# A four-layer graph network on one core: bias products of twelve rows, LSTM pieces rounded ahead of copies, stream zero ahead in the prologue, and a nesting tile ahead of the second scores

## The chip, the cores and the metric

The kernel runs on one core of a Trainium2 chip. The metric is the device time of one execution in microseconds; smaller is better. Engines: TensorE (PE: matmul; PEld: its weight loads), VectorE (DVE), ScalarE (ACT), GpSimd (POOL), SyncE (SP, which issues the DMAs).

## The reference, cut to what matters

x is [16, 512, 128], adj [512, 512]. Each of four layers takes h = relu(layernorm(x)) and adds its result to x. The first is a graph ODE with eight Euler steps; the second attention masked by adj; the third two linear layers with batch norms. The change to biases and pieces lies in the fourth, the change of the tile in the first two, which run together.

```python
def _L0_gnn_ref(...):                      # layer 0: 8 steps of
    ax = jnp.einsum('nm,bmd->bnd', adj_mx, h)
    f = alph * 0.5 * (ax - h) + h @ w_eff - h + x0
...
def _L1_gnn_ref(...):                      # layer 1
    scores = jnp.einsum('bnd,bmd->bnm', h, h) * graph[None, :, :]
    scores = jnp.where(scores == 0.0, NEG, scores)
    attention = jax.nn.softmax(scores, axis=2)
    return jnp.einsum('bnm,bmd->bnd', attention, h) + b
...
def _L3_gnn_ref(x, adj, Wg0, bg0, Wg1, bg1, Wih, Whh, bih, bhh):   # layer 3
    h = jax.nn.relu(jnp.einsum('ts,bsh->bth', adj, x @ Wg0 + bg0))
    h = jax.nn.relu(jnp.einsum('ts,bsh->bth', adj, h @ Wg1 + bg1))
    for p in range(1, MAX_SKIP + 1):
        nw = Tv // p
        wins = h[:, :nw * p, :].reshape(Bv * nw, p, Hd)
        last = _lstm_last(Wih[p - 1], Whh[p - 1], bih[p - 1], bhh[p - 1], wins)
        idx = jnp.arange(nw) * p + (p - 1)
        h = h.at[:, idx, :].set(last.reshape(Bv, nw, Hd))
    return h
```

In layer 3, adj times (x Wg + bg) is adj times x Wg plus the row sums of adj times bg: a bias of rank one, which the kernel adds by matmul.

## The kernel before

Products keep fp32's precision by splitting each operand into a rounded half (`_hi`, type fp32r, written by ACT) and the rest (`_lo`, subtracted by DVE): one product is three matmuls, hi·hi, hi·lo and lo·hi (`split_matmul`, L42 to L44). All of x stays in SBUF as X. Each engine runs its own program, written by hand in order, with semaphores between them; an engine goes on only when the instruction at its head may start. So the order of the work is the order in which each engine's program is written.

**phase_a** runs layers 0 and 1 over eight pairs of batches, one pair apart: turn i does layer 0 of pair i and layer 1 of pair i - 1. The eight Euler steps are a polynomial in adj, summed by nesting: `horner(i, stage, nts)` multiplies adj into a sum of terms, four tiles (nt) per stage, each tile four split products of 256 columns (12 matmuls). Layer 1 has two batches; `score(j, b)` is four split products of 512 columns into four banks, which the transposes of the first batch's probabilities (`probs_transposes(j, 0)`) fill before. A bank comes free when ACT has rounded it and DVE has subtracted the rest (L941, `probs_t_lo`). PE's turn has, one after the other, the probabilities' transposes of batch 0, the scores of batch 1, and the four tiles of nesting stage 0. This happens in seven turns; the first has no layer 1, the last no layer 0.

**phase_b** is layer 2. In its second half, DVE prepares layer 3's weights and biases in pieces (`extra(j)`), one behind each of the batch norm's statistics (L1419), while PE multiplies in fp32. The two biases become full tiles of 128 x 512 here, `bias`, split into hi and lo.

**phase_c** is layer 3: two streams s0 and s1, each with a pair of batches, over four turns (GROUPS). s0 uses the PSUM banks a, s1 the banks b. The prologue transposes the batch norm's result Y2 (`y_transposes`) and adds it to X (`x2`), takes layer norm statistics of the first pairs and splits them (`split_input`), convolves each batch with adj (`conv_input`), rounds and splits the result (`agg` on ACT and on DVE), and multiplies by Wg0 (`by_rows`). A turn then has `conv_h1`, `by_features`, and eleven LSTM units per stream in the order (s0, 0), (s1, 0), (s0, 1), and so on (ORDER); a unit is a step of one of the four LSTMs: units 0 and 1 for p = 1, 2 and 3 for p = 2, 4 to 6 for p = 3, 7 to 10 for p = 4. ACT applies sigmoid or tanh to each gate's bank, DVE forms the cell (`lstm_cell`), ACT its tanh, DVE h with its two halves (`lstm_h`). A first unit of an LSTM has no FORGET gate, and in four of these (FILL: s0 units 2 and 4, s1 units 4 and 7) the FORGET bank is lent to the next turn's `conv_input`: PE fills it ahead of the unit, ACT rounds it (`agg_hi`) and DVE subtracts (`agg_lo`, semaphore `drained`) before PE may take the FORGET gate of the next unit into it. Behind units 2 and 3 of each stream, ACT copies the even positions' halves into `by_class` (`copy_evens`). At the end of the units come `by_rows` for the next turn, `whole_h` (DVE adds the halves), the transposes of the result (`out_rows_of`) and its sum into X, which SP stores.

Both `by_rows` and `by_features` put the bias into a bank by two matmuls of 512 columns with an identity (`add_bias`, L1750 and L1751), four times per turn each.

## Time and profile before

| | |
|---|---|
| median of 3 runs | 1119.89 us (1119.88 to 1120.32) |
| the profiled execution, its own time | 1120.0 us |
| its span, first to last instruction | 1118.0 us |
| PE busy | 1017.4 us, 91% of the span |
| DVE busy | 874.2 us, 78% |
| ACT busy | 595.4 us, 53% |
| granted clock of PE, mean | 0.977 of 2.4 GHz |

The median and the span differ by what lies around the first and the last instruction. PE's busy time is modelled from pipelined matmuls, so a busy PE is not a PE at its peak; where PE waits, the row of the next matmul names in brackets the idle time before it and what released it. Rough places on the time axis: phase_a to about 540 us, phase_b to 657, phase_c's prologue to 700, its turns from 700, 805, 910 and 1015 us to the end.

### The profile page before, as it was taken

The numbers are of one execution on the slowest core, as the hardware profiler recorded it, in microseconds if no ns is written. First come the engines' busy times: TensorE is split into PE (matmuls) and PEld (weight loads), VectorE is DVE, ScalarE is ACT, GpSimd is POOL, SyncE is SP. The second block draws the span as 40 slices with busy tenths as digits, with TensorE's granted clock in tenths as the row PEclk, the third lists the DMA queues.
The fourth block names the chain that finished last, engine by engine and source line by source line (L and its number), as shares of the span: only waits on it lengthen the run. The fifth ranks groups of instructions, "written<-read, shape, count | busy, mean of one in ns | idle before, by whom it ended". The sixth has DMA issues, their size and how long they took to land. (4 is left out here: it accounts for less than half of the span.)

```text
span 1118.0 us, 17466 instructions
## 1 busy us (share of the span) xinstructions
PE 1017.4 (91%) x5709; PEld 884.9 (79%) x5709; DVE 874.2 (78%) x2285; ACT 595.4 (53%) x1190; POOL 84.9 (8%) x98
## 2 busy tenths in 40 slices
PE   5898999999999999986899878989998998999886
PEld 4687888898888888874687557869976996898685
DVE  6846888888888887879897876578877877686877
ACT  2325353535353544444355853766576658663863
POOL 0002020202020201011000011000100010000000
PEclk9999999999999999998899989999999999999998
DMA  7000000000000000000200100000000010001001
GB/s 197 1 11 1 1 1 1 1 0 0 0 0 0 0 0 1 0 0 1 67 1 0 11 1 1 1 1 1 14 26 1 1 39 0 1 1 38 1 1 38
DMA packets 27560, 12.80 MB, mean 11 GB/s; under 512 B 7152, under 2 KB 26480, under 8 KB 27504
## 3 DMA queue, kind: packets, MB, share of 16 engines
q1 hardware_dynamic: 27504, 12.09, 4.3%
q8 instruction: 31, 0.51, 0.2%
q14 instruction: 25, 0.20, 0.1%
HBM read 7.89 MB, written 4.19 MB: 11 GB/s over the span
## 5 line engine op out<-in xcount | busy, mean ns | idle before, releaser
L767 ACT ACTIVATE Y<-Y,neg_max 128x512 f32<-128x512 f32 x64 | 46.0, 719 | 96.1 <-DVE neg_max L958 95.8
L1649 ACT ACTIVATE Y<-bank_a,gate_bias 128x512 f32<-128x512 f32 (+2 forms) x156 | 76.1, 566 | 30.3 <-PE bank_a L1786 30.0
L1649 ACT ACTIVATE Y<-bank_b,gate_bias 128x512 f32<-128x512 f32 (+2 forms) x156 | 75.9, 565 | 13.4 <-PE bank_b L1786 12.9
L1655 ACT ACTIVATE Y<-s_c 128x512 f32<-128x512 f32 (+2 forms) x88 | 45.5, 517 | 62.7 <-DVE s_c L1920 45.8
L169 POOL TENSOR_TENSOR ln_rstd<-ln_var,pow_half 128x8 f32<-128x8 f32 (+1 forms) x24 | 39.4, 1641 | 473.1 <-DVE ln_var L163 473.1
L42 PE MATMUL bank_a<-R_hi,x_t_hi 128*128 128x384 f32 x192 | 65.0, 339 | 0.0
L43 PE MATMUL bank_a<-R_lo,x_t_hi 128*128 128x384 f32 x192 | 65.0, 339 | 0.0
L44 PE MATMUL bank_a<-R_hi,x_t_lo 128*128 128x384 f32 x192 | 65.0, 338 | 0.0
L177 ACT ACTIVATE Y<-X,ln_shift,ln_rstd 128x128 f32 (+1 forms) x128 | 51.0, 484 | 15.4 <-POOL ln_shift L171 15.4
L596 PE MATMUL bank_b<-ident,Y 128*128 128x128 f32 x320 | 45.8, 279 | 9.7 <-ACT Y L767 7.1
L740 ACT ACTIVATE x_t_hi<-bank_a 128x512 fp32r<-128x512 f32 x48 | 26.8, 589 | 49.7 <-PE bank_a L596 31.5
L1940 DVE TENSOR_TENSOR Y<-Y 128x258 f32<-128x258 f32 (+3 forms) x88 | 48.3, 549 | 3.0
L1938 DVE TENSOR_TENSOR s_h_hi<-Y 128x512 fp32r<-128x512 f32 (+2 forms) x64 | 35.1, 548 | 19.8 <-ACT Y L1655 17.9
L596 PEld LDWEIGHTS bank_b<-ident,Y 128*128 128x128 f32 x320 | 38.2, 144 | 12.5 <-ACT Y L767 7.5
L755 ACT ACTIVATE probs_t_hi<-bank_b 128x512 fp32r<-128x512 f32 x48 | 27.0, 600 | 33.2 <-PE bank_b L596 33.2
L958 DVE CUSTOM_DVE_ANT_0 Y<-Y 128x512 f32<-128x512 f32 x64 | 42.5, 683 | 0.0
L154 DVE BATCH_NORM_STATS2 ln_stats<-X 128x6 f32 (+1 forms) x192 | 39.3, 277 | 1.2 <-DVE X L932 0.6
L1914 DVE TENSOR_TENSOR Y<-Y 128x258 f32<-128x258 f32 (+2 forms) x48 | 23.9, 498 | 18.1 <-ACT Y L1649 17.9
L42 PE MATMUL bank_a<-x_t_hi,at_hi 128*128 128x256 f32 x128 | 36.7, 287 | 0.9 <-DVE x_t_lo L918 0.9
L42 PE MATMUL bank_a<-x_hi,at_hi 128*128 128x256 f32 x128 | 36.0, 281 | 1.1 <-DVE x_lo L918 1.1
L42 PEld LDWEIGHTS bank_a<-R_hi,x_t_hi 128*128 128x128 f32 x192 | 36.0, 188 | 0.7
L43 PEld LDWEIGHTS bank_a<-R_lo,x_t_hi 128*128 128x128 f32 x192 | 36.0, 188 | 0.7
(434 smaller groups left out, 3465.2 us busy)
## 6 DMA issues: line engine op xcount, KB each, us to landing
X<-in_x_dram SPq DMA_DIRECT2D x16, 256.0 KB, 4.7
out_dram<-X SPq DMA_DIRECT2D x16, 256.0 KB, 2.5
adj_rows<-in_adj_dram SPq DMA_DIRECT2D x1, 1024.0 KB, 6.0
Y<-in_L_gnn_Whh_dram SPq DMA_DIRECT2D x1, 768.0 KB, 8.2
w_raw<-in_L_gnn_W_dram SPq DMA_DIRECT2D x2, 128.0 KB, 2.1
wg_raw<-in_L_gnn_Wg_dram SPq DMA_DIRECT2D x2, 64.0 KB, 1.9
bg_raw<-in_L_gnn_bg_dram SPq DMA_DIRECT2D x2, 64.0 KB, 2.8
w_raw<-in_L_gnn_w_dram SPq DMA_DIRECT2D x1, 64.0 KB, 5.5
```

The source lines that it names most:

```text
L42: pe.matmul(out, w.hi, x.hi, start=start, stop=False, skip_group_check=shared)
L43: pe.matmul(out, w.hi, x.lo, start=False, stop=False, skip_group_check=shared)
L44: return pe.matmul(out, w.lo, x.hi, start=False, stop=stop, skip_group_check=shared)
L154: last = dve.bn_stats(self.stats[:, t, :], self.tile(X, pair, k, b))
L169: pool.tensor_tensor(rstd, self.var[:, :], pow_half[:, :], ALU.pow).then_inc(self.has_rstd, 1)
L177: last = act.activation(self.rows[:, k, b, :], self.tile(X, pair, k, b), ACT.Identity, bias=self.of_tile(self.shift, n, t), scale=self.of_ ...
L596: last = pe.transpose(bank[:, k * P:(k + 1) * P], tile, ident[:, :])
L767: act.activation(probs[:, nt, :], scores[:, nt, :], ACT.Exp, bias=neg_max[:, b, nt:nt + 1], scale=-1.0, accum_out=row_sum[:, b, nt:nt + 1] ...
L958: dve.tensor_tensor_reduce(scores[:, nt, :], scores[:, nt, :], probs[:, nt, :], -1.0, 3.0e38, ALU.add, ALU.min, neg_max[:, b, nt:nt + 1]). ...
L1649: act.activation(dst, src, ACT.Tanh if g == CELL else ACT.Sigmoid, bias=gate_bias[:, p - 1, g:g + 1]).then_inc(s.gates_read, 1)
L1655: act.activation(dst, src, ACT.Tanh).then_inc(s.has_tc, 1)
L1940: dve.tensor_tensor(tc, tc, o, ALU.mult).then_inc(s.has_h, 1)
```

## The change

It has five parts.

1. **Nesting tile.** In phase_a PE does tile 0 of nesting stage 0 between the transposes of batch 0's probabilities and the scores of batch 1; tiles 1 to 3 stay behind the scores. No other engine's order changes there.
2. **Biases.** The row sums and the bias vector are each split, and their three products for the four row tiles are laid along 12 partitions, so that one matmul of 12 rows (by_rows), or of 3 rows (by_features), with 512 columns adds a bias. DVE prepares this in `extra`, up to piece 13 instead of 10, mostly on 12 partitions; `extra` is now called behind the last four statistics too. PE's four products with diagonal tiles there take an all-ones tile in place of the bias vector's rows.
3. **Pieces.** ACT rounds a filled piece directly behind the unit's tanh; the hi copies of both streams follow s1's unit 2. DVE subtracts the piece in `lstm_h` behind the product of tc and o, ahead of the other stream's cell and of h's low half. PE takes the FORGET gate's x products last where the piece may still hold the bank (`held`), first in other second steps.
4. **Prologue.** ACT normalises eight batches of Y2 instead of ten ahead of s0's rounding. DVE finishes s0's normalisation and low half before s1's statistics. PE convolves both batches of s0 and does `by_rows(s0)` ahead of s1's second batch, with s1's first convolution behind s0's second. ACT rounds by_rows' results of s0 between the pieces of s1. 16 warming matmuls in place of 24.
5. The relu of turn 0 moves with this from the turn into ACT's prologue.

```diff
@@ phase_a, PE's turn
                     if one:
                         probs_transposes(j, 0)
+                    if zero:
+                        horner(i, 0, (0,))
+                    if one:
                         score(j, 1)
                     if zero:
-                        horner(i, 0, range(KT))
+                        horner(i, 0, (1, 2, 3))
@@ phase_b, DVE's extra(j)
                         if j == W - 1:
-                            for k in range(KT):
-                                last = dve.tensor_scalar(bias_full[:, 0, k * D:(k + 1) * D], bg_raw[:, 0, :], rows_sum[:, k:k + 1],
-                                                         None, ALU.mult)
...
                         if j == W + 2:
                             dve.wait_ge(has_bias, 3)
-                            dve.tensor_tensor(bias.lo[:, :, :], bias_full[:, :, :], as_f32(bias.hi[:, :, :]), ALU.subtract)
+                            dve.tensor_tensor(sums_lo[:, :], sums_full[:, :], as_f32(sums_hi[:, :]), ALU.subtract)
+                            dve.tensor_scalar(sums_part[:, :], as_f32(sums_hi[:, :]), masks[:, 7:8], None, ALU.mult)
+                            dve.scalar_tensor_tensor(biases[:, :, :], as_f32(bg_lo[:, :, :]), masks[:, KT + 1:KT + 2], bg_part[:, :, :],
+                                                     ALU.mult, ALU.add).then_inc(has_bias, 1)
                         if j == W + 3:
-                            dve.tensor_copy(l3["ones_diag"][:, :], ident[:, :])
+                            dve.wait_ge(has_bias, 4)
+                            dve.scalar_tensor_tensor(sums[:, :], as_f32(sums_lo[:, :]), masks[:, KT + 2:KT + 3], sums_part[:, :],
+                                                     ALU.mult, ALU.add)
+                            for k in range(KT):
+                                last = dve.tensor_scalar(l3["bias_by_tile"][:, k * D:(k + 1) * D], as_f32(biases[:, 0, :]), masks[:, k:k + 1], None, ALU.mult)
+                            last.then_inc(has_bias, 1)
...
@@ phase_c, PE
                 def add_bias(bank, n):
 
-                    pe.matmul(bank[:, :], ones_diag[:, :], bias.hi[:, n, :], start=True, stop=False, skip_group_check=True)
-                    pe.matmul(bank[:, :], ones_diag[:, :], bias.lo[:, n, :], start=False, stop=False, skip_group_check=True)
+                    part, whole = (sums_by_tile[:, :], bias_by_tile[:, :]) if n == 0 else (biases[0:3, 1, :], sums[0:3, :])
+                    pe.matmul(bank[:, :], part, whole, start=True, stop=False, skip_group_check=True)
...
-                    for g in gates_of(t):
+                    held = ahead and (s.number, n - 1) in FILL
+                    for g in sorted(gates_of(t), key=lambda g: g == FORGET and (1 if held else -1 if t == 1 else 0)):
@@ phase_c, ACT's turn
                     for s, n in ORDER:
                         lstm_step(s, u, n)
-                        if n == 2:
-                            copy_evens(s, u, hi_of)
+                        if ahead and (s.number, n) in FILL:
+                            agg(s, u + 1, AGG_0, 0, (FILL[s.number, n],))
+                        if n == 2 and s is s1:
+                            copy_evens(s0, u, hi_of)
+                            copy_evens(s1, u, hi_of)
                         if n == 3:
                             copy_evens(s, u, lo_of)
-                        if ahead and (s.number, n) in FILL:
-                            agg(s, u + 1, AGG_0, 0, (FILL[s.number, n],))
@@ phase_c, DVE's lstm_h
                     dve.tensor_tensor(tc, tc, o, ALU.mult).then_inc(s.has_h, 1)
+                    if piece is not None:
+                        agg(s, u + 1, AGG_0, 0, (piece,))
                     if between:
                         lstm_cell(between[0], u, between[1])
@@ phase_c, ACT's prologue
-                norm_y(range(0, 10))
+                norm_y(range(0, 8))
                 split_input(streams[0], 0)
-                norm_y(range(10, 12))
+                norm_y(range(8, 12))
                 split_input(streams[1], 0)
                 norm_y(range(12, B))
...
@@ phase_c, PE's prologue
                 y_transposes(range(0, Y_HEAD))
-                keep_warm(pe, bank_a[3], ident, 24)
+                keep_warm(pe, bank_a[3], ident, 16)
                 conv_input(s0, 0, 0)
-                y_transposes(range(5, 7))
-                conv_input(s1, 0, 0)
-                y_transposes(range(7, 9))
+                y_transposes(range(5, 8))
                 pe.wait_ge(s0.drained, 1)
                 conv_input(s0, 0, 1)
-                y_transposes(range(9, 11))
+                y_transposes(range(8, 10))
+                conv_input(s1, 0, 0)
+                by_rows(s0, 0)
                 pe.wait_ge(s1.drained, 1)
                 conv_input(s1, 0, 1)
-                y_transposes(range(11, 13))
-                by_rows(s0, 0)
-                y_transposes(range(13, 14))
+                y_transposes(range(10, 14))
                 by_rows(s1, 0)
```

How the rows move, at three places. The first is PE in a turn's unit 3 of s0 (banks a0 to a3 hold INPUT, FORGET, CELL and OUTPUT; `s0_h` is the unit's input, `s0_drained` says that the piece in a1 is split). Before:

```order
L42 MATMUL bank_a0<-s0_h_hi,ah_t_hi 128x512 [waits s0_gates_read]
L43 MATMUL bank_a0<-s0_h_lo,ah_t_hi 128x512
L44 MATMUL bank_a0<-s0_h_hi,ah_t_lo 128x512
L42 MATMUL bank_a2<-s0_h_hi,ah_t_hi 128x512 [waits s0_gates_read]
L43 MATMUL bank_a2<-s0_h_lo,ah_t_hi 128x512
L44 MATMUL bank_a2<-s0_h_hi,ah_t_lo 128x512
L42 MATMUL bank_a1<-s0_h_hi,ah_t_hi 128x512 [waits s0_drained]
L43 MATMUL bank_a1<-s0_h_lo,ah_t_hi 128x512
L44 MATMUL bank_a1<-s0_h_hi,ah_t_lo 128x512
L42 MATMUL bank_a3<-s0_h_hi,ah_t_hi 128x512 [waits s0_gates_read]
L43 MATMUL bank_a3<-s0_h_lo,ah_t_hi 128x512
L44 MATMUL bank_a3<-s0_h_hi,ah_t_lo 128x512
```

and now:

```order
L43 MATMUL bank_a0<-s0_h_hi,ah_t_hi 128x512 [waits s0_gates_read]
L44 MATMUL bank_a0<-s0_h_lo,ah_t_hi 128x512
L45 MATMUL bank_a0<-s0_h_hi,ah_t_lo 128x512
L43 MATMUL bank_a2<-s0_h_hi,ah_t_hi 128x512 [waits s0_gates_read]
L44 MATMUL bank_a2<-s0_h_lo,ah_t_hi 128x512
L45 MATMUL bank_a2<-s0_h_hi,ah_t_lo 128x512
L43 MATMUL bank_a3<-s0_h_hi,ah_t_hi 128x512 [waits s0_gates_read]
L44 MATMUL bank_a3<-s0_h_lo,ah_t_hi 128x512
L45 MATMUL bank_a3<-s0_h_hi,ah_t_lo 128x512
L43 MATMUL bank_a1<-s0_h_hi,ah_t_hi 128x512 [waits s0_drained]
L44 MATMUL bank_a1<-s0_h_lo,ah_t_hi 128x512
L45 MATMUL bank_a1<-s0_h_hi,ah_t_lo 128x512
```

The three products of OUTPUT's bank (a3) stand ahead of those of FORGET's (a1), which wait for the piece.

The second is ACT at unit 2 of both streams (`s0_c` is the cell whose tanh is taken, `s0_agg_hi` the piece, `by_class` the copies). Before:

```order
L1655 ACTIVATE Y2<-s0_c 128x512 [waits s0_has_c]
L1660 ACTIVATE s0_by_class_hi<-s0_h_hi 128x86x6 [waits s0_has_h_full,s0_h_lo]
L1628 ACTIVATE s0_agg_hi<-bank_a1 128x512 [waits s0_filled]
L1649 ACTIVATE Y2<-bank_b0,gate_bias 128x512 [waits s1_gates_full,s1_has_h]
L1649 ACTIVATE Y2<-bank_b2,gate_bias 128x512 [waits s1_gates_full]
L1649 ACTIVATE Y2<-bank_b3,gate_bias 128x512 [waits s1_gates_full]
L1655 ACTIVATE Y2<-s1_c 128x512 [waits s1_has_c]
L1660 ACTIVATE s1_by_class_hi<-s1_h_hi 128x86x6 [waits s1_has_h_full,s1_h_lo]
```

and now:

```order
L1694 ACTIVATE Y2<-s0_c 128x512 [waits s0_has_c]
L1667 ACTIVATE s0_agg_hi<-bank_a1 128x512 [waits s0_filled]
L1688 ACTIVATE Y2<-bank_b0,gate_bias 128x512 [waits s1_gates_full,s1_has_h]
L1688 ACTIVATE Y2<-bank_b2,gate_bias 128x512 [waits s1_gates_full]
L1688 ACTIVATE Y2<-bank_b3,gate_bias 128x512 [waits s1_gates_full]
L1694 ACTIVATE Y2<-s1_c 128x512 [waits s1_has_c]
L1699 ACTIVATE s0_by_class_hi<-s0_h_hi 128x86x6 [waits s0_has_h_full,s0_h_lo]
L1699 ACTIVATE s1_by_class_hi<-s1_h_hi 128x86x6 [waits s1_has_h_full,s1_h_lo]
```

The piece stands directly behind s0's tanh, and both copies stand behind s1's.

The third is DVE in the prologue (`X<-bank` is a sum into X, `s0_f_lo` the low half of s0's input). Before:

```order
L154 BN_STATS s1_ln3_stats<-X 128x6 [waits x2_done]
L154 BN_STATS s1_ln3_stats<-X 128x6 x7
L159 BN_AGGR s1_ln3_mv<-s1_ln3_stats 128x2 [waits s1_ln3_has_stats]
L159 BN_AGGR s1_ln3_mv<-s1_ln3_stats 128x2 x7
L162 TENSOR_SCALAR s1_ln3_neg_mean<-s1_ln3_mv 128x8 [waits s1_ln3_has_mv]
L163 TENSOR_SCALAR s1_ln3_var<-s1_ln3_mv 128x8
L186 TENSOR_SCALAR Y2<-X,s0_ln3_rstd,s0_ln3_shift 128x128 [waits s0_ln3_has_shift]
L186 TENSOR_SCALAR Y2<-X,s0_ln3_rstd,s0_ln3_shift 128x128 x7
L1888 SCALAR_TENSOR_TENSOR s0_f_lo<-Y2,s0_f_hi 128x1024 [waits s0_f_hi]
L186 TENSOR_SCALAR Y2<-X,s1_ln3_rstd,s1_ln3_shift 128x128 [waits s1_ln3_has_shift]
L186 TENSOR_SCALAR Y2<-X,s1_ln3_rstd,s1_ln3_shift 128x128 x7
L1888 SCALAR_TENSOR_TENSOR s1_f_lo<-Y2,s1_f_hi 128x1024 [waits s1_f_hi]
```

and now:

```order
L2075 TENSOR_TENSOR X<-bank_a0,X 128x4x128 [waits yt_filled]
L1932 SCALAR_TENSOR_TENSOR s0_f_lo<-Y2,s0_f_hi 128x1024 [waits s0_f_hi,x2_done]
L156 BN_STATS s1_ln3_stats<-X 128x6 x8
L161 BN_AGGR s1_ln3_mv<-s1_ln3_stats 128x2 [waits s1_ln3_has_stats]
L161 BN_AGGR s1_ln3_mv<-s1_ln3_stats 128x2 x7
L164 TENSOR_SCALAR s1_ln3_neg_mean<-s1_ln3_mv 128x8 [waits s1_ln3_has_mv]
L165 TENSOR_SCALAR s1_ln3_var<-s1_ln3_mv 128x8
L2075 TENSOR_TENSOR X<-bank_b0,X 128x4x128 [waits yt_filled]
L188 TENSOR_SCALAR Y2<-X,s1_ln3_rstd,s1_ln3_shift 128x128 [waits s1_ln3_has_shift]
L188 TENSOR_SCALAR Y2<-X,s1_ln3_rstd,s1_ln3_shift 128x128 x7
L2075 TENSOR_TENSOR X<-bank_a0,X 128x4x128 [waits yt_filled]
L1932 SCALAR_TENSOR_TENSOR s1_f_lo<-Y2,s1_f_hi 128x1024 [waits s1_f_hi]
```

The low half of s0 stands ahead of s1's statistics, and two sums into X stand between those and s1's low half.

## Rows read from the trace of the kernel before

**Rows 1.** PE's waits from 60 to 470 us: total, times, longest (us).

```profile
PE bank_b L42 <- DVE probs_t_lo L941: 6.9, 7, 1.1
```

**Rows 2.** Timeline of one turn of phase_a: start, length (us), engine, line, operation, [idle before].

```profile
297.29 1.42 DVE L918 TENSOR_TENSOR x_lo<-Y,x_hi 128x256 fp32r<-128x256 f32 x4
...
299.43 0.50 PE L42 MATMUL bank_b<-h_t_hi 128*128 128x512 f32 x1 [0.97 <-DVE probs_t_lo L941]
...
302.29 0.28 PE L42 MATMUL bank_a<-x_hi,at_hi 128*128 128x256 f32 x1
```

**Rows 3.** PE's waits from 805 to 910 us, turn 1 of phase_c.

```profile
PE bank_a L42 <- DVE s_agg_lo L1895: 5.0, 2, 3.5
PE bank_b L42 <- DVE s_agg_lo L1895: 0.5, 1, 0.5
```

**Rows 4.** Timeline of turn 1, units 2 and 3 of s0.

```profile
838.99 1.18 ACT L1660 ACTIVATE s_by_class_hi<-s_h_hi 128x516 fp32r<-128x516 f32 x1
...
839.84 0.69 DVE L1940 TENSOR_TENSOR Y<-Y 128x512 f32<-128x512 f32 x1
839.95 0.64 ACT L1628 ACTIVATE s_agg_hi<-bank_a 128x512 fp32r<-128x512 f32 x1
...
842.97 0.68 DVE L1895 TENSOR_TENSOR s_agg_lo<-bank_a,s_agg_hi 128x512 fp32r<-128x512 f32 x1
...
843.71 0.51 PE L42 MATMUL bank_a<-s_h_hi,ah_t_hi 128*128 128x512 f32 x1 [3.48 <-DVE s_agg_lo L1895]
...
847.10 2.42 ACT L1649 ACTIVATE Y<-bank_a,gate_bias 128x512 f32<-128x512 f32 x4 [2.92 <-PE bank_a L1786]
```

**Rows 5.** Busy times behind unit 2 in turns 1 and 2; clock third from the end.

```profile
844.00:848.00 4.00, 4.00 (x19) 3.21 (x19) 1.64 (x3) 1.08 (x3) 0.00 (x0) 1.00 0.00 0
948.00:952.00 4.00, 4.00 (x12) 3.15 (x12) 1.63 (x3) 0.17 (x1) 0.00 (x0) 0.61 0.00 0
```

**Rows 6.** The chain that ended last: the first output transposes of turns 0 to 2.

```profile
805.69 0.90 PE bank_a L1823 x8
...
909.73 0.89 PE bank_a L1823 x8
...
1014.81 0.90 PE bank_a L1823 x8
```

**Rows 7.** Timeline of turn 2's head, at by_features of s1.

```profile
925.63 0.69 DVE L1895 TENSOR_TENSOR s_agg_lo<-bank_b,s_agg_hi 128x512 fp32r<-128x512 f32 x1 [2.08 <-ACT s_agg_hi L1628]
...
925.95 0.39 PE L1750 MATMUL bank_b<-bias_hi,ones_diag 128*128 128x512 f32 x1
926.18 0.40 PE L1751 MATMUL bank_b<-bias_lo,ones_diag 128*128 128x512 f32 x1
```

**Rows 8.** Timeline of turn 1's tail: s1's sum of halves, and the output transposes.

```profile
908.29 2.02 DVE L1950 TENSOR_TENSOR Y<-s_by_class_hi,s_by_class_lo 128x1032 f32<-128x1032 f32 x1
...
910.46 1.04 PE L1823 MATMUL bank_b<-ident,Y 128*128 128x128 f32 x8
```

**Rows 9.** Timeline of phase_c's prologue, DVE, ACT and PE.

```profile
666.39 1.64 DVE L154 BATCH_NORM_STATS2 s_ln_stats<-X 128x6 f32<-128x128 f32 x8
...
669.01 2.13 DVE L186 TENSOR_SCALAR Y<-X,s_ln_rstd,s_ln_shift 128x128 f32<-128x128 f32 x8
672.26 1.23 DVE L1888 SCALAR_TENSOR_TENSOR s_f_lo<-Y,s_f_hi 128x1024 fp32r<-128x1024 f32 x1 [1.12 <-ACT s_f_hi L1611]
...
676.54 2.92 ACT L1697 ACTIVATE Y<-Y,bn 128x512 f32<-128x512 f32 x4
679.37 0.58 ACT L1628 ACTIVATE s_agg_hi<-bank_a 128x512 fp32r<-128x512 f32 x1
...
682.44 0.48 PE L42 MATMUL bank_a<-at_hi,s_f_hi 128*128 128x512 f32 x1
...
700.54 0.48 PE L42 MATMUL bank_a<-at_hi,s_h_hi 128*128 128x512 f32 x1
```

**Rows 10.** PE's waits from 640 to 700 us: the transposes of Y2.

```profile
PE bank_a L1857 <- DVE X L2031: 1.9, 2, 1.4
```

More of the change, by code:

```diff
@@ L20 @@
 PAIR = 2
+BIAS_ROWS = 12
 class Split:
@@ L112, in build @@
                 l3 = dict(wih_t=ah_t, whh_t=m1[:, 0:SKIP - 1, :], wg=m1[:, SKIP - 1, 0:2 * D].view("p (l d) -> p l d", l=2),
-                          gate_bias=sb(late, "gate_bias", [P, SKIP, GATES]), bias=sb_split(late, "bias", [P, 2, N]),
-                          ones_diag=sb(late, "ones_diag", [P, P], F32R))
+                          gate_bias=sb(late, "gate_bias", [P, SKIP, GATES]), sums=sb(late, "sums", [BIAS_ROWS, N], F32R),
+                          biases=sb(late, "biases", [BIAS_ROWS, 2, D], F32R), sums_by_tile=sb(late, "sums_by_tile", [BIAS_ROWS, P], F32R),
+                          bias_by_tile=sb(late, "bias_by_tile", [BIAS_ROWS, N], F32R))
                 phase_b(nc, sb, sb_split, sem, passed, bank_a, bank_b, X, ident, pow_half, ah_t, Y2, bn2, ln2, layer2, l3, rows_sum,
@@ L1322, in phase_b @@
             diag_rows = sb(tmp, "diag_rows", [P, KT, P])
-            bias_full = sb(tmp, "bias_full", [P, 2, N])
+            all_ones = sb(tmp, "all_ones", [P, P])
+            masks = sb(tmp, "masks", [BIAS_ROWS, 9])
+            sums_full = sb(tmp, "sums_full", [BIAS_ROWS, N])
+            sums_hi, sums_lo = sb(tmp, "sums_hi", [BIAS_ROWS, N], F32R), sb(tmp, "sums_lo", [BIAS_ROWS, N], F32R)
+            bg_hi, bg_lo = sb(tmp, "bg_hi", [BIAS_ROWS, 2, D], F32R), sb(tmp, "bg_lo", [BIAS_ROWS, 2, D], F32R)
+            sums_part = sb(tmp, "sums_part", [BIAS_ROWS, N])
+            bg_part = sb(tmp, "bg_part", [BIAS_ROWS, 2, D])
+            tile_part = sb(tmp, "tile_part", [BIAS_ROWS, KT, P])
             bih_col = sb(tmp, "bih_col", [P, SKIP, GATES])
             bhh_col = sb(tmp, "bhh_col", [P, SKIP, GATES])
-            wg, bias = l3["wg"], l3["bias"]
+            wg, sums, biases = l3["wg"], l3["sums"], l3["biases"]
             params_in, has_wg, has_bias = sem("l3_params_in"), sem("l3_has_wg"), sem("l3_has_bias")
@@ L1450, in extra @@
                         if j == W:
+                            dve.wait_ge(has_bias, 1)
+                            dve.tensor_tensor(masks[:, 7:8], masks[:, KT:KT + 1], masks[:, KT + 1:KT + 2], ALU.add)
+                            dve.tensor_tensor(masks[:, 8:9], masks[:, KT:KT + 1], masks[:, KT + 2:KT + 3], ALU.add)
+                            dve.tensor_tensor(bg_lo[:, :, :], bg_raw[rows, :, :], as_f32(bg_hi[:, :, :]), ALU.subtract)
                             dve.wait_ge(bias_filled, 1)
-                            dve.tensor_copy(bias_full[:, 1, :], bank_b[0][:, :]).then_inc(has_bias, 1)
+                            dve.tensor_copy(sums_full[:, :], bank_b[0][rows, :]).then_inc(has_bias, 1)
@@ new lines, in extra @@
+                            dve.scalar_tensor_tensor(sums[:, :], as_f32(sums_lo[:, :]), masks[:, KT + 2:KT + 3], sums_part[:, :],
[3 more added lines that the diff above has]
+                            last.then_inc(has_bias, 1)
+                        if j == W + 4:
+                            dve.wait_ge(has_bias, 5)
+                            for k in range(KT):
+                                last = dve.tensor_scalar(tile_part[:, k, :], as_f32(sums[:, k * P:(k + 1) * P]), masks[:, k:k + 1], None, ALU.mult)
+                            last.then_inc(has_bias, 1)
@@ L1474, in _ @@
                         product_stats(j)
+                        extra(j)
                     dve.wait_ge(y_stats, Y * PAIRS + B)
@@ L1507, in phase_c @@
         wih_t, whh_t, wg = l3["wih_t"], l3["whh_t"], l3["wg"]
-        gate_bias, bias, ones_diag = l3["gate_bias"], l3["bias"], l3["ones_diag"]
+        gate_bias, sums, biases = l3["gate_bias"], l3["sums"], l3["biases"]
+        sums_by_tile, bias_by_tile = l3["sums_by_tile"], l3["bias_by_tile"]
         has_y, y_filled, x2_done = sem("has_y"), sem("yt_filled"), sem("x2_done")
@@ L1663, in turn @@
                 def turn(u, ahead):
-                    for s in streams:
-                        relu(s, u, 0, lambda b: s.h1.hi[:, b, :, :].rearrange("p k d -> p (k d)"))
+                    if u > 0:
+                        for s in streams:
+                            relu(s, u, 0, lambda b: s.h1.hi[:, b, :, :].rearrange("p k d -> p (k d)"))
                     s0, s1 = streams
@@ L1806, in lstm_step @@
                             pe.wait_ge(s.gates_read, READS * u + before[users[-1]] + gates_of(UNITS[users[-1]][1]).index(g) + 1)
-                        if ahead and g == FORGET and (s.number, n - 1) in FILL:
+                        if held and g == FORGET:
                             pe.wait_ge(s.drained, 4 * (u + 1) + FILL[s.number, n - 1] + 1)
@@ L1920, in lstm_cell, with lstm_h @@
                     dve.tensor_tensor(c, c, s.gates[:, CELL, 0:width], ALU.add).then_inc(s.has_c, 1)
-                def lstm_h(s, u, n, between=None):
+                def lstm_h(s, u, n, between=None, piece=None):
                     unit = UNITS[n]
@@ L2014, in turn @@
                             early = following
-                        lstm_h(s, u, n, early)
-                        if ahead and (s.number, n) in FILL:
-                            agg(s, u + 1, AGG_0, 0, (FILL[s.number, n],))
+                        lstm_h(s, u, n, early, FILL.get((s.number, n)) if ahead else None)
                         if n == UN - 1:
```

53 lines of the change are left out of this document (35 added, 18 removed).

## The prediction

> **What bounds the kernel now.** I read first the busy shares of the page: TensorE (PE) is busy 91% of the span, so a change is worth what it takes out of PE's idle time, or out of PE's own work wherever PE is what the next step waits for. Then PE's waits, stretch by stretch. Between 60 and 470 us (layers 0 and 1, phase_a) PE waits for nearly one thing: seven times, 6.9 us in all, for the VectorE (DVE) subtraction that frees a bank of the attention probabilities [rows 1]. In the LSTM layer (phase_c, from about 657 us) a turn waits twice for `s_agg_lo` on stream 0, 5.0 us together, the longer wait 3.5 us, and shortly once more on stream 1 [rows 3]; the turns before and after the one shown have the same two waits, the last turn, which fills nothing ahead, has neither. Last I read the timeline around these waits and at the start of phase_c.
>
> **The nesting tile ahead of the second scores (phase_a, seven turns).** In the turn shown, PE idles 0.97 us and starts the second scores at 299.43; the split halves that the nesting tile needs (`x_lo`, four pieces from 297.29, 1.42 us) are all there by 298.7, and PE is free from 298.46 [rows 2]. The scores, twelve products of 512 columns, last until the first nesting tile starts at 302.29, 2.86 us [rows 2]; a nesting tile is twelve products of 256 columns, half of that, 1.43 us: longer than the gap. Put into it, the tile fills the gap whole, the scores start some 0.4 us later, and everything behind is up to 0.97 us earlier. DVE does not hold that back: it comes to the second nesting tile's sum before the tile is done today, and this tile now ends sooner. I take 6.5 of the 6.9 us and leave 0.05 a turn for one more change between short and long products: **-6.5 us** (bounds 0 and -6.9).
>
> **Pieces rounded ahead of copies (turns 0 to 2).** At unit 2 of stream 0, ScalarE (ACT) first copies the even classes from 838.99 and only then rounds the filled piece at 839.95; DVE subtracts at 842.97, behind the other stream's cell and the low half of h; PE, which has done the x products of two gates, stands idle 3.48 us until 843.71; ACT's gates follow at 847.10 [rows 4]. After the change, ACT rounds at 838.99 and is done by 839.65. DVE has the product of tc and o at 839.84, then the piece at once: 840.45 to 841.1. PE first does the x products of the OUTPUT gate (three of 0.23 us), so it is busy until about 840.8 and takes FORGET at 841.2. It is then 2.5 us earlier with 0.7 us less to do: 3.2 us. What could be late next is ACT: both copies (0.96 us each) now follow the other stream's tanh and end near 844.4, and the four gates of unit 3 start there in place of 847.10; PE's part would be ready at 843.9. So ACT gains 2.7, half a microsecond less than PE; walked on through units 3 to 5, no product of PE has to wait for that. The second wait (the rest of the 5.0, 1.5 us, unit 5 of stream 0) goes whole: OUTPUT's x products fill 0.5 us of it, and the piece is subtracted ahead of a cell and a low half that took about 1.2. The third, on stream 1 [rows 3], I count at 0.3. Per turn 3.2 + 1.5 + 0.3 = 5.0, times three: **-15.0 us** (bounds -7.5, where half of it moves into the next wait, and -16).
>
> **The clock behind that gap.** At 948 to 952 us, behind the gap of turn 2, the granted clock is 0.61, on its way to and from the lower level of 1.2 GHz; at 844 to 848, in turn 1, it is 1.00 [rows 5]. Turn 0 falls as turn 2 does. The turn with the fall is longer: from the transposes at 909.73 to those at 1014.81 are 105.08 us, against 104.04 from 805.69 [rows 6]. Without the gap turns 0 and 2 gain this 1.04 us each: **-2.1 us** (bounds 0 and -2.1). The Trainium skill (TensorE: Matmul & The Clock Gate, HAM oscillation) says that waits between bursts of products put the clock back down, so that each burst starts slow; by that, turn 1 would pay as well and -3.1 be gained. Turn 1's 1.00 disagrees.
>
> **One bias product in place of two.** A product of 512 columns follows the next after 0.23 us (925.95 and 926.18 [rows 7]). Sixteen of the 32 that go lie at the turns' heads (by_features). The two of stream 0 bring the last convolution 0.46 us forward. The two of stream 1 bring nothing: the low half of its second piece ends at 925.63 + 0.69 = 926.32, and today the bias products at 925.95 and 926.18 cover that [rows 7]; without them PE waits. With the few tenths that ACT gains, 0.5 us a head, four heads: **-2.0 us** (bounds 0, and -3.7 if all sixteen count). The twelve at the tails of turns 0 to 2 (by_rows) I cost at nothing: stream 1's output transposes start at 910.46, right behind DVE's sum of the halves, 908.29 + 2.02 [rows 8]; PE would reach that wait 0.9 us earlier and stay there. The last four are in the prologue's walk below. No row shows a product of 12 or of 3 rows; the nearest, with 128 rows and the same columns, is the one I use. The same page of the Trainium skill (Back-to-back issue gap) gives about 131 ns for products of 512 columns in a stream with weight loads; by it the heads would be worth about -1.1. The 0.23 us disagree.
>
> **Preparing the biases (phase_b).** DVE's extra pieces grow by some 2 us until piece 11 (two subtractions or scalings of 512 columns and eight of 128 more, on 12 partitions). PE, at its fp32 products, waits for none of them, and DVE stands idle before each of the last four statistics. I take 0 (bounds 0 and +0.5).
>
> **Last turn.** Nothing is filled, but both copies now stand ahead of unit 3's gates where only one did; half of the 0.96 [rows 4] shows: **+0.45 us**.
>
> **Stream zero ahead (prologue).** DVE now finishes stream 0's low half before it starts on stream 1's statistics. From the statistics at 666.39 to the normalisation at 669.01 are 2.62 us, the normalisation takes 2.13, ACT's rounding and DVE's low half 1.12 and 1.23 [rows 9]. Walked with these: stream 0's low half ends at 670.6 in place of 673.5, and PE convolves its first piece until 673.4. Stream 1's statistics end at 673.2, its scales on GpSimd near 675.3, its rows at 677.5, its rounding at 678.5. In ACT's queue four normalisations of Y2 (2.83 us, from 676.54 to 679.37) stand between that and the first piece of stream 0 [rows 9], so this is rounded at 681.4 in place of 679.37, and DVE hands it over at 682.65. PE's next convolution of stream 0 waits for it, idle some 7 us, and starts at 682.65, against 682.44 before [rows 9]. But before, stream 1's first convolution was already done by then; now it comes after. Before, 18.1 us pass from there to the first turn at 700.54 [rows 9]. Add that convolution (12 products, 2.8) and one set of transposes (0.4), take off four bias products (0.9) and the two waits of today (1.9 [rows 10]), add the waits that I find on the new walk (1.7, for sums into X and for stream 1's second piece) and, after so long a gap, a stretch at 1.2 GHz (1.4): 21.6. The first turn starts at 704.3 in place of 700.54: **+3.8 us** (bounds -3, if PE got all of stream 0's lead, and +5).
>
> **Sum.** -6.5 - 15.0 - 2.1 - 2.0 + 0.45 + 3.8 = -21.35. The profiled execution took 1120.0 us, 0.1 above the median of 1119.89: 1120.0 - 21.35 = 1098.65, so about 1098.5 as a median.
>
> **The rivals.**
> *The prologue costs nothing.* If the clock stays up through the gap and the waits after it are absorbed in the first head, the +3.8 goes: 1094.7. For it: turn 1's gap left the clock alone [rows 5]. Against: the order of ACT's queue, which no clock changes. 0.14.
> *The waits move on.* The copies of both streams stand together ahead of unit 3's gates, and each piece delays the low half of h by 0.6 us. If the LSTM units are bound by ACT and DVE there, half of the 15.0 stays: 1106. For it: ACT's first gates come half a microsecond later than PE allows. Against: before the change PE does not wait again in units 6 to 10 but for the short wait on stream 1 [rows 3]. 0.15.
> *The nesting tile gains nothing*, because the later scores delay the second softmax on a DVE that is nearly as busy as PE there: 1105. 0.08.
> *Slower than before:* the granted clock falls in the LSTM stage. If the denser stream of products were held at 1.2 GHz, every microsecond so spent would lose half of one; from about 43 us of it (a tenth of the stage) the 21.35 are gone, and at 60 us the time is 1128. Against it: the low stretches here follow an idle PE, and the gaps shrink. 0.03.
>
> **How the numbers follow.** The forecast as walked, 1096 to 1102, gets 0.60; with 0.14, 0.15, 0.08 and 0.03 that is 1. The range takes in the costless prologue with a little more from the heads at the low end (1093) and the half-moved waits at the high end (1107). Faster by over 0.2%, about what a measurement of this kernel can tell from no change, are all cases but the last, unless several fall together: 0.96; within 0.2%: 0.01; slower: 0.03.
>
> **What would show it.** Right: no wait of PE for `probs_t_lo` before the second scores; PE's wait for `s_agg_lo` down from 5.0 us to under 1 a turn; the clock at 1.00 behind unit 2; turns of 98 to 99 us; stream 1's output transposes still waiting for DVE; PE idle near 7 us in the prologue and the first turn near 697.5 us (704.3 less the 6.5 of phase_a). Wrong: turns of 101 us or more with ACT or DVE named as what PE or the gates wait for, or a first turn that starts before 694 us.

## The result, and the profile after

The changed kernel takes **1116.98 us** (median of 13 runs, 1116.06 to 1118.61) against 1120.69 for the kernel before (13 runs): a ratio of 0.9961, 95% interval 0.9946 to 0.9975. That is 3.7 us less, where the forecast had 21.35 and a range of 1093 to 1107. The profiled execution's span is 1116.4 us (before 1118.0), its mean granted clock 0.957 (before 0.977), and PE is busy 1034.4 us of it, 17 more than before, though the change takes products away.

Three of the predicted steps are there to be read. PE's waits from 60 to 470 us, the view of [rows 1], no longer name `probs_t_lo`; its longest are now:

```profile
PE bank_a L598 <- ACT Y L179: 1.7, 1, 1.7
PE bank_a L43 <- DVE x_lo L923: 1.1, 1, 1.1
```

The waits of turn 1 (807 to 910 us), the view of [rows 3], 5.5 us before:

```profile
PE bank_a L43 <- DVE s_agg_lo L1939: 0.2, 1, 0.2
```

The timeline at units 2 and 3 of stream 0, the view of [rows 4]:

```profile
841.70 0.58 ACT L1667 ACTIVATE s_agg_hi<-bank_a 128x512 fp32r<-128x512 f32 x1
...
843.16 0.68 DVE L1939 TENSOR_TENSOR s_agg_lo<-bank_a,s_agg_hi 128x512 fp32r<-128x512 f32 x1
...
843.90 0.50 PE L43 MATMUL bank_a<-s_h_hi,ah_t_hi 128*128 128x512 f32 x1 [0.25 <-DVE s_agg_lo L1939]
...
845.02 2.18 ACT L1699 ACTIVATE s_by_class_hi<-s_h_hi 128x516 fp32r<-128x516 f32 x2
...
846.97 2.37 ACT L1688 ACTIVATE Y<-bank_a,gate_bias 128x512 f32<-128x512 f32 x4
```

ACT rounds the piece behind the tanh, the copies follow 3.3 us later, and PE idles 0.25 us ahead of FORGET instead of 3.48.

Yet the turns did not come down to 98 to 99 us. The chain that ended last shows the first output transposes of turns 0 to 2, the view of [rows 6]:

```profile
806.70 1.73 PE bank_a L1869 x8
...
909.25 1.73 PE bank_a L1869 x8
...
1011.80 1.73 PE bank_a L1869 x8
```

Two turns are 102.55 us each, and the eight transposes last 1.73 us in place of 0.90. The busy times by stretch (columns as in [rows 5]: PE, PEld, DVE, ACT, POOL, then the granted clock) say why:

```profile
948.00:952.00 4.00, 4.00 (x19) 3.25 (x18) 2.99 (x5) 3.82 (x6) 0.00 (x0) 1.00 0.00 0
798.00:802.00 4.00, 4.00 (x30) 3.36 (x30) 3.45 (x6) 0.94 (x3) 0.00 (x0) 1.00 0.00 0
803.00:808.00 5.00, 5.00 (x22) 4.44 (x22) 3.69 (x7) 1.20 (x2) 1.84 (x2) 0.50 0.00 0
904.00:908.00 4.00, 4.00 (x21) 3.44 (x19) 3.45 (x7) 1.98 (x4) 0.00 (x0) 0.57 0.00 0
1008.00:1012.00 4.00, 4.00 (x17) 3.44 (x17) 3.00 (x3) 0.76 (x2) 0.00 (x0) 0.50 0.00 0
```

Behind unit 2 (948 to 952) the clock is now 1.00, as forecast. But in by_rows, at the end of each of the three turns, it falls to 0.50, the lower level of 1.2 GHz, while PE is busy by its records all the time; in the 15 us ahead of each fall no PE row has an idle time in brackets. Each of the three falls lasts 6.8 us. In the prologue's by_rows the clock falls too (0.50 from 700 to 704 us). In the kernel before, by_rows ran at 1.00:

```profile
804.00:808.00 4.00, 4.00 (x34) 3.79 (x32) 3.96 (x7) 1.12 (x2) 1.48 (x1) 1.00 0.02 6
```

The narrow product itself, in by_features of stream 0 (PE's timeline, then that of its weight loads, PEld):

```profile
817.92 0.49 PE L1796 MATMUL bank_a<-sums,biases 3*128 3x512 f32 x1
818.34 0.50 PE L43 MATMUL bank_a<-s_agg_hi,m_hi 128*128 128x512 f32 x1
...
819.24 0.50 PE L1796 MATMUL bank_a<-sums,biases 3*128 3x512 f32 x1
```

```profile
817.92 0.18 PEld L1796 LDWEIGHTS bank_a<-sums,biases 3*128 3x128 f32 x1 [0.37 <-issue]
818.34 0.19 PEld L43 LDWEIGHTS bank_a<-s_agg_hi,m_hi 128*128 128x128 f32 x1 [0.24 <-issue]
```

From one product to the next, with three others between, are 1.32 us. The product follows the one ahead of it (817.60) after 0.32 us, where full products follow each other after 0.23. The weights of the narrow product are loaded only as it starts, and those of the next only when it is nearly through; among full products a load starts 0.06 to 0.23 us ahead of its product.

Last the prologue on PE, the view of [rows 9]:

```profile
652.97 1.12 PE L1903 MATMUL bank_a<-ident,Y 128*128 128x128 f32 x4 [4.76 <-ACT Y L1738]
...
677.12 0.80 PE L43 MATMUL bank_a<-at_hi,s_f_hi 128*128 128x512 f32 x1 [6.94 <-DVE s_agg_lo L1939]
...
704.48 0.78 PE L43 MATMUL bank_a<-at_hi,s_h_hi 128*128 128x512 f32 x1
```

The idle time of 6.94 us is the 7 of the forecast. But from the first transposes to the first turn are 51.5 us; before, those transposes stood at 658.61 and the first turn at 700.54 [rows 9], 41.9 us. The forecast added 3.8, the trace shows 9.6.

### The profile page after: what moved, and what is told of

It reads as the page before. It is cut to its first block and busy times, and to the rows that moved or that the text cites. A ratio compares the mean times of both kernels' runs of the same rounds, so it can differ in the third digit from the quotient of the medians.

```text
span 1116.4 us, 17387 instructions
## 1 busy us (share of the span) xinstructions
PE 1034.4 (93%) x5661; PEld 893.8 (80%) x5661; DVE 877.3 (79%) x2301; ACT 594.0 (53%) x1190; POOL 84.8 (8%) x98
## 5 line engine op out<-in xcount | busy, mean ns | idle before, releaser
L1688 ACT ACTIVATE Y<-bank_a,gate_bias 128x512 f32<-128x512 f32 (+2 forms) x156 | 75.8, 562 | 11.5 <-PE bank_a L1831 11.2
L598 PE MATMUL bank_a<-ident,Y 128*128 128x128 f32 x192 | 29.9, 288 | 8.4 <-ACT Y L179 5.7
L1257 ACT ACTIVATE Y<-bank_b,b_col 128x512 f32 (+1 forms) x32 | 21.5, 690 | 28.4 <-PE bank_b L45 28.0
```

The source lines that it names most:

```text
L598: last = pe.transpose(bank[:, k * P:(k + 1) * P], tile, ident[:, :])
L1688: act.activation(dst, src, ACT.Tanh if g == CELL else ACT.Sigmoid, bias=gate_bias[:, p - 1, g:g + 1]).then_inc(s.gates_read, 1)
```

## The experiments

The theory after this result: the product of few rows (the narrow product) costs more than the two full ones that it replaces, by its weight loads and by a fall of the clock around it; the other parts do what was forecast. A turn's tail is its last stretch, by_rows and the output transposes; its head the first, with by_features. Unless said otherwise, medians are of 5 or 6 runs, beside runs of the kernel before, whose medians are 1120.5 to 1121.6. In the names below, "tile", "biases", "pieces" and "prologue" are parts 1, 2, 3, and 4 with 5.

### The biases undone, and the biases alone

```diff
@@ add_bias (with the preparation in extra)
-                    part, whole = (sums_by_tile[:, :], bias_by_tile[:, :]) if n == 0 else (biases[0:3, 1, :], sums[0:3, :])
-                    pe.matmul(bank[:, :], part, whole, start=True, stop=False, skip_group_check=True)
+                    pe.matmul(bank[:, :], ones_diag[:, :], bias.hi[:, n, :], start=True, stop=False, skip_group_check=True)
+                    pe.matmul(bank[:, :], ones_diag[:, :], bias.lo[:, n, :], start=False, stop=False, skip_group_check=True)
```

> The changed kernel with part 2 undone: two bias products of 128 rows again, tile, pieces and prologue as changed. Theory (the narrow product costs more than the two it replaces and the clock falls in by_rows because of it): 1117.0 - 3 tails x 3.2 - 4 (prologue's by_rows) - 2 (product and lost weight-load overlap) = about 1101, clock 1.00 in the stretches 800 to 812, 904 to 912, 1004 to 1016, output transposes 0.90 us for eight. Rival A (the clock falls because the earlier pieces and fewer waits make the stretch denser, whatever the bias product): 1115 to 1118, same low stretches. Rival B (the narrow product helps as forecast, the loss is elsewhere): 1119 to 1121.

Measured: 1099.47 us, ratio 0.9812 (0.9799 to 0.9825), and no low clock in any of the three tails. Without part 2 the change is worth 21.6 us.

The second kernel is the kernel before with the same lines turned the other way, and nothing else changed:

> The kernel before with part 2 alone. Theory: slower than before: three tails 2.5 to 3 us each, prologue 2 to 4, heads 1: 1130 to 1134, low clock in by_rows. Rival A (the clock falls only together with the earlier pieces): 1117 to 1120. Rival B (forecast): 1117.

Measured: 1141.11 us, ratio 1.0182 (1.0169 to 1.0195): 20 us slower, more than the theory's 10 to 14. The chain that ended last has the slow transposes at each of the three tails, and turns of 110.45 and 109.40 us where the kernel before has 104.04 and 105.08 [rows 6]:

```profile
814.35 1.73 PE bank_a L1859 x8
...
924.80 1.73 PE bank_a L1859 x8
...
1034.20 1.73 PE bank_a L1859 x8
```

So rival A of both, that the clock falls because the stretch is denser, is out: the pieces are as before here, and PE still waits 5.5 us a turn for `s_agg_lo`.

### The same product, padded with zero rows to 128

```diff
-                           sums_by_tile=sb(late, "sums_by_tile", [BIAS_ROWS, P], F32R),
-                          bias_by_tile=sb(late, "bias_by_tile", [BIAS_ROWS, N], F32R))
+                           sums_by_tile=sb(late, "sums_by_tile", [P, P], F32R),
+                          bias_by_tile=sb(late, "bias_by_tile", [P, N], F32R))
@@ extra, zeros first (and so for the tiles of by_features)
+                                dve.tensor_scalar(l3["bias_by_tile"][:, k * P:(k + 1) * P], ident[:, :], 0.0, None, ALU.mult)
```

> The changed kernel with the one bias product padded with zero rows to 128: same number of products, same result. Theory (the count of rows is what matters): the clock stays up in by_rows and the next weight load is not held: 1098 to 1102, by_features' four products 1.0 us or less. Rival C (what matters is that 512 columns of products less stand in by_rows): the clock falls all the same: 1114 to 1117.

Measured: 1098.63 us, ratio 0.9805 (0.9792 to 0.9817). One product, the same sum, only 116 or 125 rows of zeros more: 18.35 us less. In by_rows and by_features (PE's timeline) the product is now worth 0.23 us to the next one and stands behind no gap:

```profile
790.03 0.39 PE L1802 MATMUL bank_a<-bias_by_tile,sums_by_tile 128*128 128x512 f32 x1
790.26 0.22 PE L43 MATMUL bank_a<-m_hi,s_agg_hi 128*128 128x128 f32 x1
...
808.50 0.39 PE L1802 MATMUL bank_a<-sums_pad,biases_pad 128*128 128x512 f32 x1
808.73 0.39 PE L43 MATMUL bank_a<-s_agg_hi,m_hi 128*128 128x512 f32 x1
```

A tail at full clock, the chain's transposes, and PE's waits from 700 to 1000 us:

```profile
793.00:797.00 4.00, 4.00 (x36) 3.92 (x36) 3.38 (x8) 2.42 (x5) 0.00 (x0) 1.00 0.01 2
```

```profile
798.27 1.09 PE bank_b L1875 x8
896.53 1.09 PE bank_b L1875 x8
994.41 1.09 PE bank_b L1875 x8
```

```profile
PE bank_b L1875 <- DVE Y L2002: 3.0, 3, 1.2
```

The turns are 98.26 and 97.88 us, and stream 1's transposes now wait for DVE, three times 1.0 us: what the forecast expected of the change. From the first product of by_rows to the next turn's first product are 9.1 us (790.03 to 799.12); in the changed kernel it was 12.4 (796.97 to 809.38).

### A full product ahead of each narrow one

```diff
+                    pe.matmul(bank[:, :], at[:, 0, 0:P].hi, at[:, 0, :].hi, start=True, stop=False, skip_group_check=True)
                     pe.matmul(bank[:, :], part, whole, start=True, stop=False, skip_group_check=True)
```

> The changed kernel with one more product of 128 rows and 512 columns ahead of each narrow one; the narrow one overwrites its sum, so the result is the same. Theory with the narrow product as the cause by its own cost: the clock falls still, now and then, and each of 32 products adds 0.23: 1117 to 1124. Rival C (the missing columns): the clock stays up, 1105 to 1110 in spite of 32 x 0.23 more.

Measured: 1119.11 us (12 runs), ratio 0.9982 (0.997 to 0.9995). The chain shows a clean tail twice and a slow one at the third:

```profile
804.42 0.90 PE bank_a L1870 x8
...
905.74 0.90 PE bank_a L1870 x8
...
1011.25 1.73 PE bank_a L1870 x8
```

Putting the missing columns back does not undo the loss, and the padded kernel above lacks the same columns while its tails stay at 1.00: as the cause of the tails' falls, rival C is out. The added products do thin out the falls of the clock (one tail of three, and the prologue), as the theory's "now and then" allowed; what that saves, the 32 added products take back.

### Thirty-two rows, sixty-four rows

The padded kernel with 32 or 64 in place of 128 rows:

```diff
-                           sums_by_tile=sb(late, "sums_by_tile", [P, P], F32R),
+                           sums_by_tile=sb(late, "sums_by_tile", [PAD_ROWS, P], F32R),
```

> The changed kernel with the one bias product padded with zero rows to 32. If the loss goes with how few rows a product has, gradually: between 1098.6 (128 rows) and 1117 (12 rows), nearer to 1117, say 1108 to 1115, clock low in by_rows. If any product short of 128 rows does it: 1115 to 1118, the product begins behind a gap of 0.1 us and lasts 0.49. If only the odd count of 12 or 3 does it: 1098 to 1100.

> The changed kernel with the one bias product padded with zero rows to 64. If any product short of 128 rows waits for its weights and holds up those of the next: 0.49 us each with the gap of 0.1 ahead of it, as at 32 rows, and 1108 to 1112. If the wait needs a count of rows up to 32: 0.23 to the next product, 1098 to 1100. Clock in by_rows by the first: low in one tail or none; by the second: 1.00.

Measured: 1111.52 us with 32 rows (0.9904, 0.9888 to 0.992), 1105.46 with 64 (0.9857, 0.9834 to 0.9881). The rows of the products in by_rows (number, then shortest, middle and longest ns, first and last start) and the stretches of the tails, first of 32 rows:

```profile
L1803 PE MATMUL bank_a<-bias_by_tile,sums_by_tile x8: 490/498/498, 687.4 to 1000.3; 32*128 32x512 f32 x8
```

```profile
804.00:808.00 4.00, 4.00 (x20) 4.00 (x20) 1.73 (x6) 0.66 (x2) 1.04 (x2) 0.50 0.00 0
900.00:904.00 4.00, 4.00 (x30) 3.36 (x29) 3.44 (x6) 0.95 (x4) 0.00 (x0) 1.00 0.02 4
```

and of 64 rows:

```profile
L1803 PE MATMUL bank_a<-bias_by_tile,sums_by_tile x8: 492/492/498, 685.3 to 993.4; 64*128 64x512 f32 x8
```

```profile
795.00:799.00 4.00, 4.00 (x28) 3.25 (x27) 3.37 (x8) 1.76 (x4) 0.00 (x0) 1.00 0.01 2
799.00:803.00 4.00, 4.00 (x33) 3.86 (x33) 4.00 (x7) 0.84 (x2) 1.78 (x2) 1.00 0.00 0
```

With 64 rows the product and the clock of the tails are as the first case expected, but the time is 2.5 us under its 1108 to 1112.

This parts the two costs. The product itself is the same at 3, 12, 32 and 64 rows: 0.49 us, its weight load not ahead of it. The clock differs: in the profiled executions it falls in all three tails with 12 rows, in the first alone with 32, in none with 64 or 128. So 64 against 128 rows, 6.8 us, is the price of the weight loads; and 12 against 64 rows, 11.5 us, that of the clock. The traces show where each is paid. In by_features with 64 rows, from one product to the next are 1.33 us, against 0.93 with 128 (807.57 and 808.50):

```profile
810.59 0.50 PE L1803 MATMUL bank_a<-sums_pad,biases_pad 64*128 64x512 f32 x1
...
811.92 0.49 PE L1803 MATMUL bank_a<-sums_pad,biases_pad 64*128 64x512 f32 x1
```

At 16 such products that is up to 6.4 us. In by_rows it is 0.35 us a product (1.91 against 1.56), but there nearly all of it goes into the wait for DVE: to the next turn's first product are 9.2 us (792.81 to 802.04) against 9.1. So the weight loads cost their time mostly at the heads, and the tails lose by the clock: 12.4 us with 12 rows. The lower level holds 20.5 us in the three tails with 12 rows, and some 7 us more in the prologue's by_rows than with 64; half of these 27 us, about 14 as an estimate, is the most that the falls there can cost.

In the tails, then, the gap ahead of the product does not bring the clock down by itself: at 64 rows the gaps are there and the clock stays. But a full count of rows does not keep it up everywhere: in the changed prologue it falls for some 3.4 us also with 64 and with 128 rows, just behind a wait of PE of 0.6 and 1.0 us; with the two full products it stays at 1.00 there, behind a wait of 0.7. With 128 rows:

```profile
696.00:700.00 4.00, 4.00 (x24) 3.81 (x23) 3.27 (x6) 2.52 (x7) 0.98 (x2) 0.68 0.00 0
```

### The tile alone, the pieces alone, both

The first two are the kernel before with the lines of one part of the change, the third has both.

```diff
@@ tile
+                    if zero:
+                        horner(i, 0, (0,))
@@ pieces, in DVE's lstm_h
+                    if piece is not None:
+                        agg(s, u + 1, AGG_0, 0, (piece,))
```

> The kernel before with part 1 alone. Theory: as forecast, 6.5 us less: about 1114.5, with no wait for probs_t_lo ahead of the second scores. Rival (later scores push the second softmax back): within 1 us of the kernel before.

Measured: 1114.19 us, ratio 0.9944 (0.9925 to 0.9962): 7.1 us less.

> The kernel before with part 3 alone. Theory: as forecast, 15.0 + 2.1 - 0.45 = 16.7 less: 1103 to 1105, turns of 98.5 to 99.5 us, the wait for s_agg_lo under 0.5 a turn. Rival (the wait moves on to the scalar or vector engine): 8 less, 1112 to 1113.

Measured: 1103.01 us, ratio 0.984 (0.9827 to 0.9854): 18.2 us less, with turns of 98.8 and 98.5 us.

> Tile and pieces alone: two bias products of 128 rows, the prologue of the kernel before. Theory: the terms add up, 1121.2 - 7.1 - 18.2 = 1095.9, so 1095 to 1097; against it one full-row product in place of two (e7, 1094.1) is worth 1 to 2 us, which is the term that the forecast put at 2.0. Rival (with waits gone a full product is hidden everywhere): 1094, no difference to e7.

Measured: 1095.79 us, ratio 0.977 (0.9746 to 0.9793). The two add up within the noise: 25.8 us under the 1121.6 beside it, against 7.1 + 18.2 = 25.3.

### The old prologue

Parts 4 and 5 undone, once with the product of 128 rows and once with that of 12:

```diff
@@ PE's prologue
-                keep_warm(pe, bank_a[3], ident, 16)
+                keep_warm(pe, bank_a[3], ident, 24)
                 conv_input(s0, 0, 0)
-                y_transposes(range(5, 8))
+                y_transposes(range(5, 7))
+                conv_input(s1, 0, 0)
+                y_transposes(range(7, 9))
...
```

> Tile, pieces and the product padded to 128 rows, with the prologue of the kernel before (parts 4 and 5 undone). Theory (the changed prologue costs some 5 us by its own waits, also with full rows): 1093 to 1094.5. Rival (the changed prologue lost only by the narrow product): 1098 to 1099, no gain against the same kernel with the changed prologue (1098.6).

Measured: 1094.10 us, ratio 0.9759 (0.9743 to 0.9775), 4.5 under the same kernel with the changed prologue. Against the kernel with two products (1095.79) the padded one saves 1.7 by the medians, though the runs of the two overlap (1092.9 to 1096.4, and 1095.2 to 1098.2).

> The change with parts 4 and 5 undone: tile, pieces and the product of 12 or 3 rows, with the prologue of the kernel before. Theory (the prologue's price and the narrow product's are separate terms): 4.5 us (1098.6 less 1094.1, found with full rows) under the changed kernel's 1117.0, so 1111 to 1114. Rival (in the old prologue the narrow product costs as much as it does in the new): 1116 to 1118.

Measured: 1110.85 us, ratio 0.9897 (0.9874 to 0.992), 6.1 under the changed kernel, just under what was expected. That the changed prologue costs 1.6 us more where its products are narrow (6.1 against 4.5) is within the noise of the two. In its trace the clock falls in two of the three tails, and in the old prologue, for 13.6 us from 690 us on, with PE busy throughout. The same stretch with 12 rows and with 128:

```profile
696.00:700.00 4.00, 4.00 (x19) 3.87 (x19) 1.07 (x2) 1.12 (x4) 0.00 (x0) 0.50 0.00 0
```

```profile
696.00:700.00 4.00, 4.00 (x18) 3.22 (x18) 1.16 (x2) 2.23 (x6) 1.94 (x4) 1.00 0.00 0
```

From the first transposes to the first turn are 46.8 us with 12 rows and 40.7 with 128.

### The prologue mended

```diff
@@ ACT's prologue
                 norm_y(range(8, 12))
-                split_input(streams[1], 0)
-                norm_y(range(12, B))
                 s0, s1 = streams
                 agg(s0, 0, AGG_0, 0, (0,))
+                split_input(s1, 0)
                 agg(s0, 0, AGG_0, 0, (1,))
+                norm_y(range(12, B))
@@ DVE's prologue
                 x2(range(5, 6))
+                agg(s0, 0, AGG_0, 0, (0,))
                 s1.ln.normalise_dve(dve, X, pair_of(s1, 0), 0)
-                x2(range(6, 7))
+                x2(range(6, 8))
                 split_input(s1, 0)
-                agg(s0, 0, AGG_0, 0, (0,))
-                x2(range(7, 9))
+                agg(s0, 0, AGG_0, 0, (1,))
+                x2(range(8, 9))
...
-                agg(s0, 0, AGG_0, 0, (1,))
```

> The changed kernel with full rows (e3, 1098.6) and the prologue mended: stream 0's first piece is rounded by the scalar engine ahead of stream 1's input and of the last four normalisations of Y2, and subtracted by the vector engine ahead of stream 1's normalisation. Theory (the changed prologue loses by the order of the scalar engine's queue, 6.6 us of idle TensorE, and by the fall of the clock behind it): the wait goes, 5 to 7 us less, 1092 to 1094, and the clock stays at 1.00 in the stretch behind. Rival (stream 1's input sets the end of the prologue in any order): 1096 to 1099.

Measured: **1090.15 us**, ratio 0.9718 (0.9696 to 0.9741): the best of all, 8.5 under the padded kernel that it mends (5 to 7 were expected), 4 under the one with the old prologue, and 31 under the kernel before. DVE hands the first piece over 6 us earlier (it started at 675.26 in the padded kernel), the long wait is gone, and the first turn starts 38.5 us behind the first transposes at 652.25, 3.4 less than in the kernel before:

```profile
669.15 0.68 DVE L1945 TENSOR_TENSOR s_agg_lo<-bank_a,s_agg_hi 128x512 fp32r<-128x512 f32 x1
...
690.74 0.48 PE L43 MATMUL bank_a<-at_hi,s_h_hi 128*128 128x512 f32 x1
```

## Why the prediction was wrong

**The nesting tile** (-6.5): right, -7.1.

**The pieces, the clock behind the gap, the last turn** (-15.0 - 2.1 + 0.45 = -16.65): right in its mechanism, a little more in size, -18.2; the three terms were not measured apart. The rival that the waits move on to ACT or DVE did not come true.

**One bias product in place of two** (-2.0, bounds 0 and -3.7): this is the step that failed. The text said that no row shows a product of 12 or of 3 rows and priced it as the nearest, with 128 rows. With 128 rows that price was good: 0.23 us, worth 0.8 (1099.47 to 1098.63) to 1.7 us (1095.79 to 1094.10), both near the noise. With 12 and 3 rows the sign turns: 1116.98 - 1099.47 = +17.5 us. Two things are in it: 6.8 us for weight loads that lie beside no product, and 11.5 us for the clock in by_rows, at the lower level for 6.8 us of each of the three tails and longer in the prologue. The step that put the twelve products of the tails at nothing failed with it: their cover, stream 1's output transposes waiting for DVE, holds with 128 rows (1.0 us a tail), but at the lower clock PE, not DVE, ends the tail, and by_rows with the transposes takes 12.4 us and not 9.1. The bounds had a side of gain only; nothing in the trace excluded a loss.

The Trainium skill bears on the first of the two. TensorE: Matmul & The Clock Gate, section LDWEIGHTS (loading the stationary operand), says that a weight load of 32 rows takes as long as one of 128, the columns alone count; the trace agrees, 0.18 us at 3 rows and 0.19 at 128. The same page of the Trainium skill, section The mechanism, says that the queue pulls a weight load ahead of products in flight where its row group does not conflict or where it goes to the background buffer. By the trace the load of a narrow product, and the one behind it, is not pulled ahead; whether the row groups are why, no run here shows.

**The clock.** The slower rival, given 0.03, did not come true as a slower kernel, but it had the right engine and the wrong cause: it let a denser stream of products bring the clock down and set against it that low stretches here follow an idle PE. The clock fell in the tails with PE busy in every window; yet in the same tails with two full products, or with the padded one, it did not. The Trainium skill (TensorE: Matmul & The Clock Gate, HAM oscillation) says that waits between bursts of products put the clock back. Behind the prologue's 6.94 us of idle time the trace agrees: PE's rows from 677.72 to 678.57 stand 0.43 us apart and not 0.23. The falls in the tails are of another kind: no wait stands ahead of them, and at 64 rows the same small gaps do not bring them.

**The prologue** (+3.8): right in its mechanism and near in size, 3.7 (1099.47 - 1095.79) with two products and 4.5 with the padded one. The 9.6 us in the trace of the changed kernel are this and the narrow product at the lower clock. The mended order shows that the order of the queues was what cost it, as the text had walked; it changes ACT's and DVE's together, so their shares are not shown apart.

**The sum.** -7.1 - 18.2 + 4.5 - 1.7 + 18.35 (1116.98 less 1098.63) = -4.2, against 3.7 less measured. The last three terms are differences along one chain of runs and add up by construction; what the sum tests is that tile and pieces add. Without the narrow rows the kernel takes 1098.63, close to the forecast of 1098.5. That is partly luck: the kernel before took 1121.12 beside it, so 22.5 us were gained and not 21.35, tile and pieces gave 2.2 more than their terms, and the prologue cost 0.7 more than its own.

Open: the padded product saves 0.8 us with the changed prologue and 1.7 with the old one, by medians of runs that overlap. PE's wait at the end of phase_b is 5.7 to 5.8 us in every kernel that writes zeros and 4.8 in the others, so the zeros probably cost the difference to the 2.0 of the forecast; writing them earlier was not tried. Nor is it shown what in a product of few rows brings the clock down, only that in the tails its gaps and its missing columns do not do it alone; or why the clock fell for 3.4 us in the changed prologue with 64 and 128 rows.

## What to carry to other kernels

A matmul with fewer rows was not a cheaper matmul here: price it by a measured row of its own shape, and where there is none, give the bounds a side of loss. A product of a few rows between full ones can cost more than two full ones; filled up with zero rows to 128, it cost PE no more than any full product. And look at the clock in the stretch where an edit stands, not only behind idle time.

## What the runs showed of the hardware that was not expected

- Among products of 512 columns and 128 rows, one starts 0.23 us behind the other. With 3, 12, 32 or 64 rows the product's record is 0.49 us long at the full clock, it starts some 0.1 us late, and the next product starts 0.42 us behind it.
- The granted clock fell from 1.00 to 0.50 while PE was busy without a break (803 to 808 us, 5.00 of 5.00), in three tails of three with 12 rows (two of three with the old prologue, and in that prologue itself), one with 32, none with 64 and 128, where it fell only in the changed prologue, for 3.4 us. These are single profiled executions; the medians (1117.0, 1111.5, 1105.5, 1098.6) go the same way.
